# A quantised two-linear block, a shared and a routed feed-forward layer on one core: batch 1 of the first linear gets buffers of its own, and the shared result is added by another engine

### What is the reference?

```
def _smooth_quant_linear(x, w):
    s = sqrt(max(amax over tokens |x|, EPS) / max(amax over outputs |w|, EPS))
    xs, ws = x / s, w * s
    x_q, w_q = rows of xs, ws divided by their own scale, rounded to -127..127
    return x_q @ w_q.T * x_scale * w_scale.T
def xattn(xe, guw, dw):            # per batch: first linear, then second
    gate, up = split(_smooth_quant_linear(layernorm(xe), guw))
    return _smooth_quant_linear(silu(gate) * up, dw)
x = x + tanh(g_xattn) * xattn(x, ...)
n = layernorm(x)
scores = sigmoid(gate_w @ n) + gate_b;  weights, indices = top_k(scores, 4), normalised
shared = silu(n @ w1_shared) * (n @ w3_shared) @ w2_shared
routed = sum over the 4 experts of  weight * silu((n @ w1[e]) * (n @ w3[e])) @ w2[e]
x = x + tanh(g_ffn) * (shared + routed)
```

### What was edited?

- **Buffers of batch 1.** Batch 1 of the first linear gets its own `xa1b`, `wa1b`, `wscale1b`, `s_row1b`, `hidb`, `xq_t1b`, `wq_t1b` and small tensors, all in the ring slots that hold no weights yet, and its own PSUM banks 4 and 5. `uses(b, L)` counts the batches that took the common set before. Batch 1's rows for the router, `xn2b`, lie in the ring too, so that `ln_apply(2, 2)` no longer waits for batch 1's scatters.
- **Ring.** Since the ring is now in use at first, `fill_shared` waits for the gate of batch 1 (`a_ready` 8), and `fill_first` for the last first linear (`mm_e1` 16) and for batch 1's scatters. `fill` is cut into pieces that are placed singly.
- **Shared result.** `sh_add` on DVE is gone. ACT multiplies bank 7 by the gate into one of two halves of `spare` (`sh_out_gated`), and POOL adds that to `acc` (`shared_added`). ACT waits for the addition two tiles earlier before it writes a half again.
- **Orders.** The lists of PE, ACT, DVE, POOL and the loads on SP are written in another order.

```
+        xa1b = sb("xa1b", [P, ROWS, D], F32, at=ring_at)
+        wscale1b = sb("wscale1b", [P, D], F32, at=ring_at + ROWS * D * 4)
+        wa1b = sb("wa1b", [P, ROWS, D], F32, at=ring_at + 2 * W13 * 4)
...
+        hidb = sb("hidb", [P, ROWS, D], F32, at=ring2_at)
+        xq_t1b = sb("xq_t1b", [P, KC, ROWS * P], BF16, at=ring2_at + ROWS * D * 4)
...
+        sh_out = spare[:, :, :].rearrange("p r i -> p (r i)").rearrange("p (k d) -> p k d", k=2)
+        def uses(b, L):
+            return (0, 0, 1, 3)[b] if L == 1 else b
...
+        def bank_of(b, L, n):
+            return bank[(4 if apart(b, L) else 2 * (L - 1)) + n % 2]
...
+            def shared_added(t):
+                pool.wait_ge(s["sh_y_e"], t + 1)
+                g.tensor_tensor(acc_tile(t), sh_out[:, t % 2, :], acc_tile(t), ALU.add).then_inc(
+                    s["sh_added"], 1)
...
+            def fill_shared(part):
+                if part < 2:
+                    if part == 0:
+                        pool.wait_ge(s["a_ready"], 2 * ROWS)
+                    fill_half(0, 0, part, load_routed(0))
+                else:
+                    fill_out(0, 0, free, load_routed(0))
+
+            def fill_first(part):
+                if part < 2:
+                    if part == 0:
+                        pool.wait_ge(s["mm_e1"], B * ROWS)
...
             def c1(t, half):
-                        pe.wait_ge(s["ready2"], 1)
+                        pe.wait_ge(s["ready1"], 1)
+                        pe.wait_ge(s["ready3"], 1)
...
+            def sh_out_gated(t):
+                act.wait_ge(s["sh_y"], t + 1)
+                if t >= 2:
+                    act.wait_ge(s["sh_added"], t - 1)
+                nc.scalar.activation(sh_out[:, t % 2, :], bank[7][:, :], ACT.Copy,
+                                     scale=gates[:, 1:2]).then_inc(s["sh_y_e"], 1)
...
-                if n == 1 and b:
-                    dve.wait_ge(s["xq_t1"], ROWS * b)
-                if n == 2 and 0 < b < B - 1:
-                    dve.wait_ge(s["scattered"], 16 * SCATTERS * b)
+                if n == 1 and uses(b, 1):
+                    dve.wait_ge(s["xq_t1"], ROWS * uses(b, 1))
+                if n == 2 and b == 2:
+                    dve.wait_ge(s["scattered"], 16 * SCATTERS)
...
-            def sh_add(t):
-                dve.wait_ge(s["sh_y"], t + 1)
-                v.scalar_tensor_tensor(acc_tile(t), bank[7][:, :], gates[:, 1:2], acc_tile(t),
-                                       ALU.mult, ALU.add).then_inc(s["sh_y_e"], 1)
```

More of the change, by code:

```diff
@@ L299, in _ @@
             load_batch(3)
-            for b in range(1, B):
-                sp.wait_ge(s["wq_t1"], ROWS * b)
-                load_weights(b)
-                sp.wait_ge(s["wq_t2"], ROWS * b)
-                load_down(b)
+            load_weights(2)
+            load_down(1)
+            load_down(2)
+            load_weights(3)
+            load_down(3)
             sp.wait_ge(s["consts"], 1)
@@ L451, in fill @@
                 load_next(2)
+            def fill(n, slot, free13, free2, load_next):
+                free13()
+                wait_alone()
+                for m in range(2):
+                    fill_half(n, slot, m, load_next)
+                fill_out(n, slot, free2, load_next)
             def free():
@@ L1316, in _ @@
+            copy_logits(2)
+            a2(6)
+            sh_out_gated(5)
+            scores(2)
+            copy_s(3, 2)
             a2(7)
-            copy_logits(2)
-            scores(2)
-            smooth_root(3, 2)
+            sh_out_gated(6)
+            for n in range(4):
+                over_scale(3, 2, n)
             a1(8)
-            copy_s(3, 2)
-            for n in range(3):
-                over_scale(3, 2, n)
-            a1(9)
-            quantised_copy(3, 2, 0)
-            over_scale(3, 2, 3)
@@ L1709, in _ @@
                 w_scales(0, 1, r)
+            for c in range(2):
+                w_max(1, 1, c)
             ln_apply(1, 1)
+            for c in range(2, 4):
+                w_max(1, 1, c)
             ln_stats(2, 1)
-            for r in range(3):
+            for c in range(2):
+                x_max(1, 1, c)
+            first_out(0, 0)
+            ln_apply(2, 1)
+            for r in range(1, 3):
                 first_out(0, r)
```

1014 lines of the change are left out of this document (560 added, 454 removed), and 2 rows, old and new, of the table names.

### What did one profiled run look like?

How to read it: one execution, slowest core, us unless ns; L and a number is a source line. 1 busy time by engine, 2 the same in 40 slices (tenths; PEclk the granted TensorE clock), 3 DMA queues, 4 the chain that set the end, 5 groups by cost and what they waited for, 6 DMA issues and landing times.

```text
span 898.6 us, 16658 instructions
## 1 busy us (share of the span) xinstructions
PE 777.7 (87%) x4476; PEld 692.0 (77%) x4485; DVE 453.5 (50%) x916; ACT 293.8 (33%) x572; POOL 504.9 (56%) x361
## 2 busy tenths in 40 slices
PE   3565869887996879999999999998899999999991
PEld 3343557676675869999999999997799999889991
DVE  5877977897867763333334334333243333233331
ACT  1425536446451113233233233232133233132230
POOL 1734066074178761150687652685880487888882
PEclk9667979999999899999999999999899999999996
DMA  7439167179233543252456444454553358869999
GB/s 259 148 106 325 47 249 284 48 265 389 72 146 112 205 128 111 83 179 71 147 179 199 147 148 135 147 182 123 185 168 106 115 182 207 181 130 221 216 210 279
DMA packets 68858, 153.54 MB, mean 171 GB/s; under 512 B 6720, under 2 KB 8768, under 8 KB 68832
## 3 DMA queue, kind: packets, MB, share of 16 engines
q0 software_dynamic: 24400, 70.86, 30.2%
q1 hardware_dynamic: 32768, 59.03, 19.3%
q10 hardware_dynamic: 11664, 23.33, 7.1%
HBM read 85.43 MB, written 67.76 MB: 170 GB/s over the span
## 4 chain that ended last, share of the span: by engine, by line
PE 52%; POOL 18%; DVE 13%; issue 5%; DMA 4%; ACT 3%; ACTq 1%; POOLq 1%; SPq 0%; DVEq 0%
PE bank L600 27%; PE bank L617 14%; POOL acc L570 10%; POOL ring_lo L436 4%; PE bank L1013 3%; PE bank L608 2%; PE bank L625 2%; DMA wa<-in_ctx_dram 2%; POOL ring_hi L434 2%; DVE amax L1457 1%; PE bank L710 1%; ACTq L1163 1%; PE bank L728 1%; POOL ring_lo L446 1%; DVE xa L1450 1%
## 5 line engine op out<-in xcount | busy, mean ns | idle before, releaser
L600 PE MATMUL bank<-ring_hi,xr_hi 128*128 x632 | 163.1, 339 | 17.0 <-DVE xr_lo L1920 17.0
L600 PE MATMUL bank<-ring_hi,xr_lo 128*128 x632 | 155.7, 328 | 0.0
L600 PE MATMUL bank<-ring_lo,xr_hi 128*128 x632 | 155.4, 328 | 0.0
L434 POOL CAST ring_hi<-raw 128x1408 fp32r<-128x1408 f32 x34 | 47.0, 1381 | 162.5 <-PE bank L600 152.9
L600 PEld LDWEIGHTS bank<-ring_hi,xr_hi 128*128 128x128 f32 x632 | 110.7, 192 | 25.1 <-issue 18.9
L1069 ACT ACTIVATE ht_hi<-bank 128x384 fp32r<-128x384 f32 x95 | 46.6, 491 | 253.3 <-PE bank L608 253.3
L1929 DVE TENSOR_TENSOR ht_lo<-bank,ht_hi 128x384 fp32r<-128x384 f32 x79 | 44.1, 558 | 154.3 <-ACT ht_hi L1069 154.2
L617 PE MATMUL bank<-ring_hi,ht_hi 112*128 (+3 forms) x285 | 114.8, 403 | 3.6 <-DVE ht_lo L1929 1.3
L600 PEld LDWEIGHTS bank<-ring_hi,xr_lo 128*128 128x128 f32 x632 | 113.2, 191 | 0.0
L600 PEld LDWEIGHTS bank<-ring_lo,xr_hi 128*128 128x128 f32 x632 | 112.7, 191 | 0.0
L617 PE MATMUL bank<-ring_lo,ht_hi 112*128 (+3 forms) x285 | 112.6, 395 | 0.0
(11 more groups left out here) (181 smaller groups left out, 1274.6 us busy)
## 6 DMA issues: line engine op xcount, KB each, us to landing
raw<-in_L_ffn_w_routed_dram POOLq DMA_DIRECT2D x32, 704.0 KB, 4.9
x_in<-dispatched SPq DMA_DIRECT2D x79, 264.0 KB, 2.9
expert_out<-zero_rows ACTq DMA_DIRECT2D x9, 2304.0 KB, 19.6
expert_out<-y_out SPq DMA_DIRECT2D x79, 256.0 KB, 2.0
raw<-in_L_ffn_w_routed_dram POOLq DMA_DIRECT2D x16, 448.0 KB, 4.3
dispatched<-zero_rows SPq DMA_DIRECT2D x1, 4224.0 KB, 27.6
acc<-in_x_dram SPq DMA_DIRECT2D x4, 1024.0 KB, 11.4
wa<-in_fside_BxS2xS_dram SPq DMA_DIRECT2D x4, 1024.0 KB, 6.5
```

What stands on the lines that cost most here:

```text
L434: g.tensor_copy(hi, raw13[:, :, m, :]).then_inc(s[rounded], 1)
L600: last = mm(outs[m], half[:, c * P:(c + 1) * P], ring13(w, slot_at, c, m), start=(c == 0 and half is x_hi and w is ring13_hi), stop=(c == ...
```

### How fast was the old version?

| | us |
|---|---|
| runs (three) | 901.5, 904.07, 904.13; median 904.07 |
| the profiled execution | 900.27, of which the span from first to last instruction is 898.6 |
| PE busy | 777.7 (87%) |
| POOL busy | 504.9 (56%) |
| DVE busy | 453.5 (50%) |
| ACT busy | 293.8 (33%) |

### What was expected?

A chain through all engines bounds the first stage; PE alone bounds the second, left unchanged. Terms -9.2 to batch 1's gate, -5.5 to the last `first_out(3, r)`, +0.4 to tile 0 sum to -14.3 us: 887 us, range 868 to 904.

### Did it help?

Run time went down by 0.62%.

The changed kernel takes 898.11 us in the median of 20 runs, the kernel before 902.68 us in the median of 20 on the same chips: a ratio of 0.9938, with a 95% interval of 0.9921 to 0.9954. Forecast were 887 us, 14 to 17 us less; measured are 4.6 us less by the medians, 5.6 by the ratio. The profiled execution took 893.16 us (span 891.4), 7.1 less than that of before, 900.27.

A forecast was written before the change was run, and what follows sets the result against it.

The forecast's parts named there:

- (a): To batch 1's gate: `ln_apply(1, 1)` loses its stall, -6.6 us; eight maxima ahead of batch 0's gate, +5.5; taken as -1.1.
- (b): Between batch 0's gate and batch 1's last column maximum: six maxima, done earlier, are missing there, -4.1 us.
- (c): To batch 1's gate: of the 8.08 us wait for the second linear's weights, `load_down(1)`, half goes, -4.0 us.
- (d): Before the last `first_out(3, r)`: six `sh_add` leave DVE, -4.4 us; ACT's slack covers its new instructions.
- (h): After batch 1's gate: `c1(0, 0)` waits for `scores(0)` behind `clear_results`, starting at 111.9 instead of 108.95, +2.9 us.
- (i): Under `choose(0)`, `weights_and_ranks(0)` and `rows(0)`: three small DVE operations stand until POOL's current instruction ends, +6.5 us.
- (e), (f) and (g): Batch 1's gate to last `first_out(3, r)`: third `load_down` wait -4.0, `ln_apply(2, 2)` wait -1.0, batch 2's eight maxima -5.5 us.
- from T to tile 0: From the last `first_out(3, r)`'s end (T) to tile 0's start: `choose(3)` stalls -4.3, additions +2.5, `fill_first` +2.2; sum +0.4 us.
- the first (fewer stalls): POOL's instructions fall beside DVE's waits and PSUM reads, and the `load_down(1)` gain counts whole: -27.1 us, 873; chance 0.22.
- The second: The gain is eaten: POOL's sixteen additions stall DVE for all their 20.4 us; 901.7 us, no change; chance 0.12.
- The third: POOL's slower additions, 1.276 us against DVE's 0.740, carry the chain themselves: 899 us, no change; chance 0.07.
- The fourth: Shared expert starts late: `c1(0, 0)` slips if batch 1's gate comes after 97.1; slower, 911 us; chance 0.13.

The follow-up runs named there:

- run 6: Kernel before, with only the split of the shared expert's weights moved behind `residual(0)`, loads unmoved: 900.89 us, ratio 0.9976.
- run 4: Changed kernel with all sixteen additions of the shared result back on DVE as `sh_add`, without ACT's multiplications and POOL's additions: 898.52 us, ratio 0.9962.
- run 5: Changed kernel with three issues of zeros (second `clear_results`) moved from ahead of `scores(0)` to behind `over_scale(1, 2, 7)`: 893.53 us, ratio 0.9906.
- run 1: Changed kernel with all three `fill_first` pieces behind `smoothed_weights(3, 2)` and additions 5 and 6, still ahead of `residual(3)`: 892.5 us, ratio 0.9893.
- run 2: Changed kernel with two `fill_first` pieces behind `smoothed_weights(3, 2)` and additions 5 and 6, the third behind `residual(3)`: 888.66 us, ratio 0.9854.
- the last kernel of run 9: Changed kernel with `fill_first` split around `residual(3)`, its third piece behind `shared_added(14)`, `scores(0)` ahead of zeros, `out_row` early, additions 7 to 9 spread: 882.97 us, ratio 0.9795.
- the first of run 9: Changed kernel with `fill_first` split around `residual(3)` and `scores(0)` ahead of the zeros, `out_row` in its old place: 888.01 us, ratio 0.9819.
- run 3: Changed kernel with `fill_first` back in its old place, behind batch 2's scatters and ahead of batch 3's: 901.79 us, ratio 0.9988.
- run 7: Changed kernel with `ln_apply(1, 1)` again waiting until PE has transposed batch 0's four token tiles: 895.3 us, ratio 0.9940.

### Why was the prediction wrong?

The direction was right, and up to T most of the mechanism, with two terms that came out by luck; the size was wrong: of the 16.65 us won up to T, 13.35 were given back before tile 0.

**Up to T.** (a) held for `ln_apply(1, 1)`, and run 6 shows that it was the split, not the shared buffer, that made it slow. Batch 0's gate came 3.0 us earlier, not 1.1, and (a) had its parts wrong. Only six of the eight maxima that I charged with 5.5 us were new ahead of that gate (sixteen stand there on DVE, ten before). The wait of 2.67 us for PE ahead of `ln_apply(1, 1)` (DVE's timeline of before), which I left out, went too, and an `ln_apply` of batch 2, 1.92 us, came in. (a) and (b) together gave 9.6 us at the last maximum, not 5.2. (c), half of 8.08, was -4.0 and measured so: from that maximum to the gate 40.9 us before, 36.9 after. That is luck: the half stood between all and nothing, the wait went wholly (no wait of PE for `wa` is left there), and what else the new lists moved in that stretch was not separated. (d) was 1.8 to 3.15 (run 4). (h) gave 111.9, and 112.8 was measured, but the agreement is luck too: the gate came 4.4 us earlier than I had it, and those were lost again, since `ratio(2, 1)` stood 2.96 us under the split (at 99.13 on DVE, with ACT behind it) and the issuing took 8.4 us (102.71 to 111.11 on ACT) instead of 6.35. Run 5 shows that the issuing cost 3.6 us at T. From the gate to T I had -5.5 and got -3.0; the stalls (i) under `choose(0)` and `rows(0)` are a part of it. Which of (e), (f) and (g) fell short was not separated.

**The step that failed** is "from T to tile 0", and in it the sentence "`fill_first` begins at T instead, and lies under `choose(2)` ... I take half, +2.2". Its sum was +0.4; measured were +13.35. Nearly all of that lies between T and the end of `residual(3)`: 44.2 us, against 31.8 before. I had looked for what the pieces would cover in `choose(2)`, and not at what stands right behind T on DVE: three products of the gate, two maxima, the ratio. All of batch 3's second linear hangs on these. The rows above, each less its undisturbed length, give (5.20-1.09) + (3.02-0.16) + (1.25-0.23) + (1.40-0.17) + (1.33-0.17) = 10.4 us of stalls, though the one at 236.09 lies under additions. Runs 1 and 2 took the pieces out of the way and got 3.9 and 8.35 us back at `residual(3)`.

The stalls on DVE are not the whole of it. From T to the end of `residual(3)`, first after, then before (the third number from the end is the granted clock), and one row of PE in the changed kernel:

```profile
215.45:259.65 44.20, 34.15 (x177) 26.47 (x176) 34.01 (x62) 16.57 (x34) 28.62 (x19) 0.85 0.18 52
```

```profile
232.11:263.90 31.79, 28.89 (x174) 22.73 (x173) 21.79 (x60) 14.34 (x31) 16.41 (x15) 1.00 0.20 78
```

```profile
244.39 0.95 PE L710 MATMUL bank<-ring_hi,xt_hi 128*128 128x352 f32 x2 [4.70 <-DVE h L1730]
```

PE did nearly as many products, 177 and 174, but they took 5.3 us longer. (So the 7.9 us of the shared-tile rival are not all products that moved.) Twice it had waited for DVE, 3.51 us for the gate's products (until 220.62) and 4.70 us for `h`, which DVE's new list puts behind the scales; behind each wait, from 220 to 226 and from 244.4 to 250, its granted clock was 0.50, the lower of its two levels (1.2 of 2.4 GHz). In run 2 the first wait is gone and the second is still there, 4.32 us; there 35.5 us lie between T and the end of `residual(3)`, 3.7 more than before. What this wait and the clock behind it are worth was not tried. Of the 13.35 us up to tile 0, the last kernel of run 9 has 8.9 back (93.6 us from T); the rest is not accounted for.

Two assumptions under that step fell too. "Until POOL's current instruction ends" was too short: where POOL's instructions follow each other without a pause, DVE may stand through several of them (6.69 us in run 5, longer than any one of POOL's 1.285 us tiles). And the stalls of `choose(3)`, which I counted as gone (-4.3), came back in another dress: 3.34 us at 280.85 under three additions in a row. The Trainium skill ("SBUF — State Buffer", Who interferes with whom) says that `tensor_reduce` never contends with POOL on this chip. The trace agrees: the row maximum at 241.12, a TENSOR_REDUCE, takes 1.22 us in the middle of the split at 239.97, while the scale right behind it is stretched. So the prediction's "a DVE instruction that reads and writes SBUF stands still while POOL works there" was too wide.

**The rivals.** Of those on record, the first (fewer stalls) failed with the rest. The second had the right mechanism and the wrong culprit: of the 10.4 us of stalls 9.4 lie under `fill_first` and 1.0 under additions, which hold up the cast of `choose(3)` by another 3.2; and with the additions back on DVE (run 4) the time does not differ by more than the intervals. The third named 899 us, close to what was measured, but by luck: had POOL's additions been what the chain waits for, run 4 would have been faster. The fourth did not happen: the gate came at 91.4, well ahead of its 97.1.

**What was not foreseen at all** is the 3.9 us behind tile 0. It arises in the first two tiles: from tile 0's first transposes on PE to those of tile 2 are 13.97 us before and 10.45 after. In the kernel before, `shifted` begins at 323.08, under an operation of `fill(2, ...)` that runs from 322.61, and takes 3.80 us. In the changed one `shared_added(15)` holds POOL until 318.97, `shifted` begins at 320.02, ahead of that operation (320.36), and takes 1.34 us; POOL's operation takes 4.08 us instead of 3.18. The other profiles with `out_row` in its old place agree: where `shifted` takes 3.3 to 3.8 us (runs 1, 4, 5, 6 and the first of run 9), the two tiles take 14.0 to 15.5 us, and where it takes 1.34 to 1.38 (runs 2, 3 and 7), 10.5. So the same instructions can meet either way. That the stage behind tile 0 moves one for one was a claim about PE; the start of the stage is not PE's alone. These 3.5 us can be a part of the 10.7 us over which the changed kernel's runs spread; the rest stays open.

### What carries over to other kernels?

When an engine's bulk work is moved, write down what the engine that stood still under it (here DVE under POOL's splits) does in the first microseconds under the new place, and whether the chain hangs on it: here stalls on the chain cost most of their length, and PE's clock fell behind two of them. Bulk work goes where that engine waits for others, in pieces, and a row of pieces without a pause counts as one long piece. And a gain in an early stage is only worth what the next meeting point of all chains lets through: forecast that point's new date from every queue that feeds it, POOL's own length included (run 3).
